# Three of the four adjacency loads move from SyncE's queue to ScalarE's

**Profiler page.** The page is one execution under the profiler, slowest core; times in us unless marked ns, Lnnn a source line. Parts: engine busy times, 40 slices in busy tenths (PEclk is TensorE's granted clock), DMA queues, the critical chain, the costliest instruction groups (busy, mean ns, idle before and its releaser), DMA issues.

```text
span 135.2 us, 2504 instructions; the slowest of 8 cores (132.7 to 135.2 us)
## 1 busy us (share of the span) xinstructions
PE 118.0 (87%) x815; PEld 105.8 (78%) x815; DVE 99.3 (73%) x304; ACT 69.1 (51%) x196; POOL 56.5 (42%) x83
## 2 busy tenths in 40 slices
PE   4994998899986899999999999999899998789700
PEld 4984956799865899999999998999699865458500
DVE  0249444759988797799979779998868984685663
ACT  3428551688395818380858354070674953332170
POOL 7735032102039503371676899859930191000000
PEclk9998599999999999999999999999999999999995
DMA  5999800000000000000000210000000000000004
GB/s 133 153 292 320 276 11 5 0 2 7 0 0 0 5 0 0 7 0 0 7 0 0 95 65 0 0 0 5 0 2 0 7 0 0 0 0 0 0 0 155
DMA packets 2478, 5.23 MB, mean 39 GB/s; under 512 B 288, under 2 KB 928, under 8 KB 2464
## 3 DMA queue, kind: packets, MB, share of 16 engines
q1 hardware_dynamic: 2304, 4.53, 12.1%
q0 software_dynamic: 160, 0.52, 1.2%
HBM read 4.53 MB, written 0.52 MB: 37 GB/s over the span
## 4 chain that ended last, share of the span: by engine, by line
PE 70%; ACT 10%; DVE 9%; DMA 5%; issue 4%; SPq 1%; DVEq 0%
PE ps L1108 16%; PE ps L1288 13%; PE ps L1302 13%; PE ps L1339 9%; PE ps L1130 8%; DMA adj_sb<-in_adj 5%; PE ps L1434 3%; PE ps L1422 2%; ACT TH L516 2%; DVE X L868 2%; ACT X L701 2%; PE ps L1525 1%; ACT b_hi L516 1%; PE ps L1218 1%; DVE F L1090 1%
## 5 line engine op out<-in xcount | busy, mean ns | idle before, releaser
L431 POOL TENSOR_TENSOR gL<-g,gH 128x256 fp32r<-128x256 f32 x21 | 16.2, 801 | 16.7 <-ACT gH L516 16.6
L1288 PE MATMUL ps<-gH,BTH 128*128 128x256 f32 x128 | 17.0, 286 | 0.0
L1302 PE MATMUL ps<-gL,BTH 128*128 128x256 f32 x128 | 16.7, 283 | 0.0
L516 ACT ACTIVATE gH<-g 128x256 fp32r<-128x256 f32 x28 | 10.9, 415 | 10.2 <-DVE g L908 9.6
L1302 PEld LDWEIGHTS ps<-gL,BTH 128*128 128x128 f32 x128 | 16.0, 191 | 0.1
L1288 PEld LDWEIGHTS ps<-gH,BTH 128*128 128x128 f32 x128 | 15.9, 190 | 0.1
L908 DVE SCALAR_TENSOR_TENSOR g<-ps,cols,addend 128x256 f32<-128x256 f32 x28 | 12.1, 479 | 3.8 <-PE ps L1302 3.4
L902 DVE SCALAR_TENSOR_TENSOR addend<-g,cols,ps 128x256 f32<-128x256 f32 x32 | 13.1, 469 | 0.0
L1130 PE MATMUL ps<-BTH 128*128 128x512 f32 x47 | 12.5, 400 | 0.0
L1339 PE MATMUL ps<-QH,TH 128*128 128x256 f32 (+1 forms) x40 | 11.2, 280 | 0.5 <-ACT SV L516 0.5
L1339 PE MATMUL ps<-QL,TH 128*128 128x256 f32 (+1 forms) x40 | 11.1, 279 | 0.0
(11 more groups left out here) (261 smaller groups left out, 312.6 us busy)
## 6 DMA issues: line engine op xcount, KB each, us to landing
adj_sb<-in_adj SPq DMA_DIRECT2D x4, 256.0 KB, 6.9
x<-in_x SPq DMA_DIRECT2D x1, 512.0 KB, 9.7
nv<-in_nv_pack SPq DMA_DIRECT2D x1, 512.0 KB, 10.5
l_pack<-in_l_pack SPq DMA_DIRECT2D x1, 512.0 KB, 10.8
x_pack<-in_x_pack SPq DMA_DIRECT2D x1, 384.5 KB, 3.1
x_pack<-in_x_pack SPq DMA_DIRECT2D x1, 256.0 KB, 7.1
w_pack<-in_w_pack SPq DMA_DIRECT2D x1, 256.0 KB, 8.6
out_x<-X SPq DMA_DIRECT2D x1, 256.0 KB, 2.4
```

Of the source, the lines that this page charges most:

```text
L431: G.tensor_tensor(gL[new][:, a], g[new][:, a], raw(gH[new][:, a]), ALU.subtract).then_inc(pool_done, 1)
L516: return A.activation(out_, in_, ACT.Copy, **more)
L1288: T.matmul(wide(a), BTH[:, m, block_of(a)], z[:, m], start=m == 0 and a % 2 == 0, stop=False, skip_group_check=True)
L1302: last = T.matmul(wide(a), BTH[:, m, block_of(a)], zl[:, m], start=False, stop=a % 2 == 1 and m == NB - 1, skip_group_check=True)
```

**Starting point.**

| what | value |
|---|---|
| measured time, median of 3 | 136.29 us (136.1 to 136.7) |
| profiled execution | 137.02 us |
| its span, slowest core (core 2) | 135.2 us |
| spans of the 8 cores | 132.7 to 135.2 us |
| busy share TensorE, VectorE, ScalarE, GpSimd | 87%, 73%, 51%, 42% |
| share of the chain that ended last: TensorE, ScalarE, VectorE, DMA | 70%, 10%, 9%, 5% |
| load of `xT0`, issue to landing | 384.5 KB, 3.1 us |
| loads of the four adjacency blocks, issue to landing | 256 KB each, median 6.9 us |

**Computes.**

```python
# x: (16, 512, 128), adj: (512, 512), rows normalized to their degree
def graph_conv(x, adj, w_loop, w_neigh, b):
    return x @ w_loop + adj @ (x @ w_neigh) + b
h = relu(graph_conv(x, adj, w1_loop, w1_neigh, b1))
h = relu(graph_conv(h, adj, w2_loop, w2_neigh, b2))
x = layernorm(x + (x + h) * 0.5)
x = layernorm(x + L1(x, adj))   # 8 Euler steps of an adjacency diffusion
x = layernorm(x + L2(x, adj))   # row sums of adj and of a softmax, 7 products
x = layernorm(x + L3(x, adj))   # attention over 256 edges, scattered to nodes
```

**Modification.** The loads of adjacency blocks 0, 2 and 3 are issued by ScalarE, at the head of its program and ahead of its table load. SyncE issues the others, in the order that is left. Nothing else differs: the same bytes, destinations, semaphores and waits.

```diff
         @block.sync
         def _(sync):
-            for what in ("xT0", "adj0", "adj1", "adj2", "xT1", "adj3", "w", "w2", "x", "nv", "ends", "l2", "l3"):
+            for what in ("xT0", "adj1", "xT1", "w", "w2", "x", "nv", "ends", "l2", "l3"):
                 dst, src = loads[what]
                 sync.dma_start(dst, src).then_inc(loaded[what], 16)
...
         @block.scalar
         def _(ac):
             A = nc.scalar
+            for what in ("adj0", "adj2", "adj3"):
+                dst, src = loads[what]
+                ac.dma_start(dst, src).then_inc(loaded[what], 16)
             A.preload_act_table_set("natural_log_exp_and_others")
```

**Effect.** New time over old: 1.0186, so slower.

The changed kernel took 139.31 us (median of 6, 138.11 to 142.03) beside 136.57 us before; the ratio is 1.0186 with a 95% interval of 1.0148 to 1.0224. So it is slower, and whether by more or less than 2% is not settled. The profiled execution is one of two that the ratio leaves out: it took 141.28 us, and two of its cores, one on each die, ran for a long stretch at half clock. It is read core by core for that reason.

The account below looks back on a forecast made before the run. The prediction took loads, short of DMA throughput, to bound the first 13 us. A slip of +0.2 to +0.7 us on the slowest core, passed on to the end, went with a forecast of 136.8 us, range 135.0 to 138.2 us.

Parts of the forecast that it names:

- fixed TensorE work passes a late start on to the end: After the first products: TensorE work of fixed order follows and passes the slip of loop.0 and z.0, 0.5 to 1 us, on.
- two queues add no bandwidth, they change who is served first: Loads at the head: DMA engines already busy at 155, then 293 GB/s; a second queue moves no fewer bytes.
- xT0 complete after 770 KB, 1.5 to 2 us later on every core: Head loads: queues served in turn, xT0's 384.5 KB complete at 5.3 to 5.9 us instead of 3.85 us.
- the slowest core slips least, by 0.2 to 0.7 us: Start of TensorE's products: block 1 hid some of z's slip on the slowest core; other cores nearer to +1 us.
- the sum: Slowest core, first 13 us: z's slip less what block 1 hid, +0.2 to +0.7 us.
- block 1 lands as before: Block 1's load: complete after about 1,280 KB instead of 896 KB, but issued 0.5 us sooner, so landing unchanged.
- The prediction's own rival: First stretch: two queues lift 155 towards 293 GB/s, time about 135.0 us; faster by over 0.5% given chance 0.27.

**Why the prediction was right about the side and wrong about the size.**

**The main cause.** With three adjacency loads on a second queue, xT0, the load that TensorE's first real products need, landed later. In the profiled execution of each kernel ScalarE's first copy from it started at 4.74 to 7.91 us instead of 3.81 to 4.53 us, 6.25 instead of 4.14 us in the mean of the eight cores. TensorE's first product from it moved from 7.43 to 8.97 us in the mean, and up to 10.49 us on one core. With one queue and only the order changed, block 0 ahead of xT0 and the first two adjacency blocks no later than before, the kernel took 138.02 us beside 136.16 us (ratio 1.0137); with blocks 0 and 2 ahead of xT0 it took 143.08 us. With TensorE held back by 24 instead of 16 filler products in both kernels, the changed loads took 138.81 us and the loads of before 138.52 us. So such a loss needs no second queue, and the difference between the two sets of loads all but vanishes when TensorE starts late anyway. Take the 36 cores of the six profiled kernels with 16 or 24 fillers and SyncE's loads not held (before, after, both with 24, only block 0 on ScalarE, block 0 first on one queue) whose mean clock was 0.98 or more: a line through span against start of the first product has a slope of 0.94 us per us, and none lies over 0.39 us off it. By that line the 1.54 us of the mean are worth some 1.4 us, an estimate; the rest of the 2.7 us is the fall of the clock, told below. It also bears out the step that fixed TensorE work passes a late start on to the end.

**Forecast: two queues add no bandwidth, they change who is served first.** Right in sum. In the mean of the cores 114 GB/s moved until 3.4 us and 188 GB/s from there to 6.8 us before, 86 and 228 GB/s after: 302 and 315 added up, where the loads of before with 24 fillers had 338. The Trainium skill, in the page "DMA: Bandwidth & Descriptors", section "Issuing engines are not separate DMA queues", says the same, that loads issued by different engines run on the same 16 DMA engines and interleave, and that only issue time is saved; these sums agree.

**Forecast: xT0 complete after 770 KB, 1.5 to 2 us later on every core.** About right in the mean (2.1 us), wrong as a bound. Four of the eight cores, at 7.14 to 7.91 us, were 3 to 4 us later than before. The count of bytes gives when most of a load is there, not when its last part is. By the packets in the trace, 112 of xT0's 128 rows were in by 5.24 us on the latest core, but the last at 7.43 us; before, these were 3.05 and 3.29 us on the same core. By 7.0 us that core's two queues had started packets of 0.59 and 0.41 MB, more than xT0 and block 0 hold, and neither had landed. With only block 0 on ScalarE's queue the mean was the same 6.32 us, so the two blocks queued behind it are not the cause. The same page of the Trainium skill, section "Queues, rings and completion order", has each DMA engine go round between its queues packet by packet. The trace of the changed kernel agrees, with 239 and 214 packets started on the two queues by 7.0 us on that core. With ScalarE's three loads issued at 3.94 us, behind 2,308 KB on SyncE's queue, no such turns show: the first packet of ScalarE's queue started at 8.43 us and block 0 landed at 13.56 us. Why the last rows come so late on some cores, and why a queue that starts later waits so long, is open.

**Forecast: the slowest core slips least, by 0.2 to 0.7 us, since block 1 had hidden part of it; the others nearly 1 us.** This is the step that failed: the sum allowed 0.2 to 0.7 us, and the kernel lost 2.7 us. It took the slowest core of one execution as the one that would stay slowest. That core, with a span of 135.2 us where the eight had 132.7 to 135.2 us, was itself one whose granted clock had fallen to 0.50 (stretch, busy us of TensorE, its weight loads, VectorE, ScalarE and GpSimd, then granted clock, DMA share, GB/s):

```profile
13.00:14.00 1.00, 1.00 (x6) 1.00 (x6) 1.00 (x2) 0.01 (x1) 0.82 (x1) 0.50 0.94 274
```

The time is set by whichever core is worst, and the spread between cores grew: of the cores whose clock stayed high (0.98 or more), the mean span rose from 133.3 us (51 cores of seven later executions of the kernel before) to 134.2 us (20 cores of four of the changed one), but the largest from 134.0 to 135.5 us.

**Not in the sum: the clock.** This is the second step that failed: the prediction put a further fall of the clock at nothing. In the kernel before, 5 of 56 cores had a mean clock under 0.98, with spans up to 135.1 us; in the changed kernel 12 of 32, with spans up to 137.5 us. In its profiled execution, which is not among the four, two cores fell to the 1.2 GHz level behind an idle stretch of 2.2 and 2.5 us ahead of the first product. Beside a core with nearly as late an xT0 and a clock at the 2.4 GHz level, one of them lost 3.6 us by it. The mean of the slowest core's span rose by 2.9 us (134.2 to 137.1 us, the same seven and four executions). As an estimate from these, 1.5 us of it is the later start (the rise of the largest span at a high clock, 134.0 to 135.5 us) and the remaining 1.4 us the clock. The Trainium skill, page "TensorE: Matmul & The Clock Gate", section "What's actually happening", says that the granted rate follows how busy TensorE has recently been; the trace agrees, as the clock fell behind the idle stretch on both cores, though on two others, idle for 2.3 and 2.5 us, it did not fall. More filler at the head, 24 products instead of 16, hardly helped (138.81 beside 139.31 us): it made the cores with an early xT0 start later too.

**Forecast: block 1 lands as before.** Off by 0.7 us in the mean of the cores: its maximum was taken at 7.39 to 9.34 us after, 6.89 to 8.56 us before. In the two chains followed, on the cores that started late, block 1 no longer stood, so it cost nothing there.

**Rivals.** The prediction's own rival was that two queues lift the rate of the stretch from 3.4 to 6.8 us and so bring block 1 a microsecond or more earlier. That stretch did rise, from 188 to 228 GB/s in the mean, but the 3.4 us before it fell from 114 to 86 GB/s, and block 1 came 0.7 us later. That the adjacency blocks' landing is the cost does not hold for this change, but it does elsewhere: with all other loads held until xT0 had landed the kernel took 140.18 us on one queue, though xT0 was early. That the second queue costs by itself is not needed for this change, but is not out in general. With only block 0 on ScalarE's queue the kernel took 142.31 us and the first copy from xT0 started at 6.32 us in the mean; with block 0 ahead of xT0 on one queue it was 138.02 us and 5.74 us. With all other loads held it was 141.94 us on two queues, and block 0 was reduced from 8.35 us on in the mean, beside 140.18 us and 7.06 us on one. In both pairs a load came later on two queues; in the first, 5 of 32 cores then had a mean clock below 0.97, beside 1 of 32. Why it comes later is open.

**What to carry to other kernels.**

In this kernel the order in which the loads are issued works as a priority list, and the second queue changed it: one load of 256 KB issued beside the first critical one made that one be used 2.2 us later in the mean (6.32 instead of 4.14 us). Before moving loads to another queue, ask which transfer releases the first product and what would be in flight beside it, and look at all cores, since the worst one sets the time. Count with the granted clock too: one core that got its load 0.65 us after another lost 3.6 us more through it.

**What was not expected of the hardware.**

- Whether the clock falls was not settled by the length of the idle stretch alone: core 1 of the changed kernel fell after 2.2 us without a product (7.81 to 10.02 us), core 2 kept its clock through 2.5 us (7.18 to 9.73 us).
- Two loads issued at the same moment on two queues landed almost together, though of different sizes: on all eight cores the first copy from xT0 (384.5 KB) and the first reduction of block 0 (256 KB) were 0.16 to 0.21 us apart, at 4.7 us on one core and 7.9 us on another. With only block 0 on ScalarE's queue the trace shows it by packets: on every core the last packet of xT0 ended 0.16 to 0.18 us before the last of block 0, and the 16 small packets that close block 0 ran from 4.55 to 7.20 us on the latest core. So most parts of both loads were early, and both waited for the same late rest.
- Two identical starts differ a lot by core: the same 384.5 KB load, issued at 0.73 us everywhere, was used 3.2 us earlier on core 6 than on core 4.
